# A graph layer on one core: every third one-hot of the sorted pieces is made by ACT instead of DVE

## The edit

Of the pieces ahead of the last 100, every third one-hot is made on ACT: the column offset minus key (Identity, one column per row group), then for each of the two row groups the absolute value of the count plus that offset (Abs), and over both groups the Relu of one minus that, in place. It waits for its own column and for its own Abs in between. DVE leaves these out, and TensorE waits for the one engine or the other. ACT does a quad's one-hots behind the quad's positions and index.

```diff
@@ -28,6 +28,7 @@
 PIECE_SLOTS = 12
 HOT_SLOTS = 9
 PIECE_AHEAD = 3
+ACT_HOTS = 3
 PIECE_LAG = 5
 PIECE_END = 6
 ROWS_LOADED = 4
@@ -277,6 +278,8 @@
         wkey = sb("wkey", [P, 2, CMAX])
         piece_ring = sb("piece_ring", [P, PIECE_SLOTS, GMAX, ROW])
         hot_n = sb("hot_n", [P, HOT_SLOTS, GMAX, LOC])
+        off = sb("off", [P, 2, GMAX])
+        one_col = ones_f
 
         sumT = hot_t[:, :, :, :, :].rearrange("p b g w t -> p (b g w t)").bitcast(F32)[:, 0:2 * LOC].rearrange("p (b n) -> p b n", b=2)
         vec_cols = sb("vec_cols", [P, 2, NW])
@@ -349,6 +352,9 @@
         s_index = sem("s_index")
         s_row_key = sem("s_row_key")
         s_hot_n = sem("s_hot_n")
+        s_hot_a = sem("s_hot_a")
+        s_off = sem("s_off")
+        s_apart = sem("s_apart")
         s_piece = sem("s_piece")
         s_summed = sem("s_summed")
         s_hot = sem("s_hot")
@@ -394,6 +400,14 @@
 
             s = max(o for o in range(NS) if piece0[o] <= n)
             return piece_signals(s, n - piece0[s])
+
+        def by_act(n):
+
+            return n % ACT_HOTS == ACT_HOTS - 1 and n < piece0[NS - 1] + ahead
+
+        def hots_of_act(n):
+
+            return min(n, piece0[NS - 1] + ahead) // ACT_HOTS
 
         def by_partition(ap):
             return ap.rearrange("(p w) d -> p w d", w=NW)
@@ -688,15 +702,16 @@
                 n = piece0[s] + c
                 if c == 0:
                     dve.wait_ge(s_lists, s + 1)
-                dve.wait_ge(s_piece_in[n % PIECE_SLOTS], 16 * (n // PIECE_SLOTS + 1))
-                if n >= HOT_SLOTS:
-                    dve.wait_ge(s_piece, piece_signals_at(n - HOT_SLOTS))
-                G = ROW_GROUPS[s]
-                v.scalar_tensor_tensor(out=hot_n[:, n % HOT_SLOTS, 0:G, :],
-                                       in0=iota_ps.unsqueeze(1).to_broadcast([P, G, LOC]),
-                                       scalar=wkey[:, s % 2, c:c + 1],
-                                       in1=piece_ring[:, n % PIECE_SLOTS, 0:G, KEY:ROW].to_broadcast([P, G, LOC]),
-                                       op0=ALU.add, op1=ALU.is_equal).then_inc(s_hot_n, 1)
+                if not by_act(n):
+                    dve.wait_ge(s_piece_in[n % PIECE_SLOTS], 16 * (n // PIECE_SLOTS + 1))
+                    if n >= HOT_SLOTS:
+                        dve.wait_ge(s_piece, piece_signals_at(n - HOT_SLOTS))
+                    G = ROW_GROUPS[s]
+                    v.scalar_tensor_tensor(out=hot_n[:, n % HOT_SLOTS, 0:G, :],
+                                           in0=iota_ps.unsqueeze(1).to_broadcast([P, G, LOC]),
+                                           scalar=wkey[:, s % 2, c:c + 1],
+                                           in1=piece_ring[:, n % PIECE_SLOTS, 0:G, KEY:ROW].to_broadcast([P, G, LOC]),
+                                           op0=ALU.add, op1=ALU.is_equal).then_inc(s_hot_n, 1)
                 lag = FOLD_LAG[s]
                 if c >= lag:
                     fold(s, c - lag)
@@ -900,6 +915,24 @@
                 a.activation(edge_ring[:, g % EDGE_SLOTS, :, KEY], key_f[:, g * LOAD_TILES:(g + 1) * LOAD_TILES],
                              ACT.Copy).then_inc(s_row_key, 1)
 
+            def hot_piece(s, c):
+
+                n = piece0[s] + c
+                G, k = ROW_GROUPS[s], hots_of_act(n)
+                act.wait_ge(s_lists, s + 1)
+                act.wait_ge(s_piece_in[n % PIECE_SLOTS], 16 * (n // PIECE_SLOTS + 1))
+                a.activation(off[:, k % 2, 0:G], piece_ring[:, n % PIECE_SLOTS, 0:G, KEY], ACT.Identity,
+                             bias=wkey[:, s % 2, c:c + 1], scale=-1.0).then_inc(s_off, 1)
+                if n >= HOT_SLOTS:
+                    act.wait_ge(s_piece, piece_signals_at(n - HOT_SLOTS))
+                act.wait_ge(s_off, k + 1)
+                for g in range(G):
+                    last = a.activation(hot_n[:, n % HOT_SLOTS, g, :], iota_h[:, :, 0], ACT.Abs, bias=off[:, k % 2, g:g + 1])
+                last.then_inc(s_apart, 1)
+                act.wait_ge(s_apart, k + 1)
+                a.activation(hot_n[:, n % HOT_SLOTS, 0:G, :], hot_n[:, n % HOT_SLOTS, 0:G, :], ACT.Relu,
+                             bias=one_col[:, :], scale=-1.0).then_inc(s_hot_a, 1)
+
             def copy_sum(n):
                 act.wait_ge(s_sumT, n + 1)
                 if n >= 2:
@@ -927,7 +960,9 @@
                     act.wait_ge(s_edge_last, 16)
                     a.activation(edge_last[:, KEY:ROW], key_f[:, FULL:NT], ACT.Copy).then_inc(s_row_key, 1)
                 for what, s, i in side[q] + (after if q == NQ - 1 else []):
-                    if what == "degrees":
+                    if what == "piece" and by_act(piece0[s] + i):
+                        hot_piece(s, i)
+                    elif what == "degrees":
                         ws = slice(*batches[s])
                         act.wait_ge(s_var, s + 1)
                         a.activation(rstd[0:NODE_P, 1, ws], rstd[0:NODE_P, 0, ws], ACT.Sqrt).then_inc(s_root, 1)
@@ -957,6 +992,9 @@
                 a.activation(ps_y[w % 2][0:NODE_P, 0:D], rows_b[0:NODE_P, 4, :], ACT.Identity,
                              scale=acc[0:NODE_P, w, F:SUM]).then_inc(s_bias, 1)
 
+            for c in range(ahead):
+                if by_act(piece0[NS - 1] + c):
+                    hot_piece(NS - 1, c)
             for w in range(NW):
                 bias(w)
                 copy_sum(w)
@@ -1019,7 +1057,10 @@
             def piece(s, c):
                 n = piece0[s] + c
                 many, banks = BANK_PIECES[s], len(ps_piece[s])
-                pe.wait_ge(s_hot_n, n + 1)
+                if by_act(n):
+                    pe.wait_ge(s_hot_a, hots_of_act(n + 1))
+                else:
+                    pe.wait_ge(s_hot_n, n + 1 - hots_of_act(n + 1))
                 if c % many == 0:
 
                     if c >= many * banks:
```

## The computation

```python
h = jnp.maximum(_layernorm(x, axis=-1), 0.0)
in_deg = jnp.minimum(segment_sum(ones, dst, N), 511)
out_deg = jnp.minimum(segment_sum(ones, src, N), 511)
sum3d = segment_sum(edge_attr @ W_sum + b_sum, src, N)
cent_term = sigmoid(centralities @ W_cent + b_cent)
vor_term = sigmoid(voronoi_values @ W_vor + b_vor)
out = x + h + z_in[in_deg] + z_out[out_deg] + cent_term + vor_term + sum3d
```

## Baseline

| what | value |
|---|---|
| time, median of 3 runs (lowest, highest) | 3016.93 us (3009.42, 3021.67) |
| the profiled execution: time, span | 2997.41 us, 2995.6 us |
| granted TensorE clock, mean | 0.759 |
| busy share: PE, DVE, POOL, ACT | 62%, 59%, 58%, 31% |
| 2000 to 2400 us of the span: PE, DVE, ACT, POOL busy | 271.25, 234.31, 112.74, 229.74 us; POOL x239 |
| 2700 to 2850 us (the start of the tail): PE, DVE, ACT busy | 125.02, 120.76, 25.00 us |
| chain that ended last, largest shares | another core or an unknown queue 34%, DVE 19%, PE 16%, issue 14%, ACT 8% |

### Its profile

The page is one execution under the profiler, slowest core; times in us unless marked ns, Lnnn a source line. Parts: engine busy times, 40 slices in busy tenths (PEclk is TensorE's granted clock), DMA queues, the critical chain, the costliest instruction groups (busy, mean ns, idle before and its releaser), DMA issues.

```text
span 2995.6 us, 43804 instructions
## 1 busy us (share of the span) xinstructions
PE 1849.7 (62%) x10099; PEld 1458.8 (49%) x10099; DVE 1775.1 (59%) x5652; ACT 913.8 (31%) x4498; POOL 1736.5 (58%) x1769
## 2 busy tenths in 40 slices
PE   4644445545555556566666666556666767667877
PEld 1223333333433344355555555545555656556765
DVE  6554456656666653366666566656565555556877
ACT  2322222233333433232332333323222222221133
POOL 5666556665666665655555656655555655552366
PEclk6756667676666677787787788778778778779999
DMA  4345433333333444375665555546666556666798
GB/s 126 86 135 153 118 101 103 108 101 106 103 102 102 117 120 128 110 201 166 176 181 164 166 164 166 165 134 180 174 184 166 164 158 184 178 184 185 206 271 216
DMA packets 487361, 453.18 MB, mean 151 GB/s; under 512 B 64740, under 2 KB 449910, under 8 KB 487101
## 3 DMA queue, kind: packets, MB, share of 16 engines
q1 hardware_dynamic: 417854, 314.06, 39.8%
q0 software_dynamic: 65952, 123.52, 12.6%
q10 hardware_dynamic: 3294, 12.80, 1.3%
HBM read 320.32 MB, written 129.73 MB: 150 GB/s over the span
## 4 chain that ended last, share of the span: by engine, by line
another core or an unknown queue 34%; DVE 19%; PE 16%; issue 14%; ACT 8%; POOL 3%; DMA 2%; SPq 2%; DVEq 2%; ACTq 0%; POOLq 0%
ACT junk L885 6%; PE bank L1033 5%; DVE acc L722 3%; DVE hot_dh L630 3%; DVE hot_n L695 3%; POOL sorted L542 3%; DVE hot_dl L630 2%; PE bank L979 2%; PE bank L1068 2%; PE bank L1049 2%; DVE hot_w L630 2%; SPq L434 1%; DVE gate_normed L761 1%; DVE hot_t L630 1%
## 5 line engine op out<-in xcount | busy, mean ns | idle before, releaser
L542 POOL DMA_INDIRECT sorted<-edge_ring,pos_i x1660 | 1609.4, 970 | 1114.4 <-ACT pos_i L895 563.6
L885 ACT ACTIVATE junk<-bank,mark_col 128x100 bf16<-128x100 f32 x1664 | 549.7, 342 | 1637.8 <-remote 1328.0
L1033 PE MATMUL bank<-piece_ring,hot_n 128*125 128x129 f32 x5320 | 889.5, 322 | 186.3 <-DVE hot_n L695 132.5
L1033 PEld LDWEIGHTS bank<-piece_ring,hot_n 128*125 128x125 f32 x5320 | 832.1, 230 | 275.4 <-DVE hot_n L695 162.6
L695 DVE SCALAR_TENSOR_TENSOR hot_n<-bank,wkey,piece_ring 128x250 f32<-128x250 f32 x1330 | 623.6, 470 | 5.9 <-issue 3.7
L722 DVE TENSOR_TENSOR acc<-bank,acc 125x129 f32 x1330 | 377.8, 284 | 387.4 <-remote 307.8
L1016 PE MATMUL bank<-hot_w,after_b 128*128 128x400 bf16 x416 | 181.1, 435 | 423.1 <-ACT junk L885 403.6
L1056 PE MATMUL bank<-hot_dl,hot_dh 128*125 128x100 bf16 x1661 | 208.5, 280 | 314.6 <-DVE hot_dh L630 265.2
L1056 PEld LDWEIGHTS bank<-hot_dl,hot_dh 128*125 128x125 bf16 x1661 | 183.3, 191 | 346.0 <-DVE hot_dh L630 280.9
L630 DVE TENSOR_TENSOR hot_dl<-dst_parts,bank 128x400 bf16<-128x400 bf16 x416 | 147.4, 354 | 339.6 <-remote 301.8
L885 ACT ACTIVATION_READ_ACCUMULATOR junk<-bank,mark_col 128x1 f32 x1664 | 337.2, 203 | 0.0
(11 more groups left out here) (109 smaller groups left out, 1349.3 us busy)
## 6 DMA issues: line engine op xcount, KB each, us to landing
piece_ring<-sorted SPq DMA_DIRECT2D x1330, 130.0 KB
edge_ring<-in_edge_attr_dram SPq DMA_DIRECT2D x332, 320.0 KB
sorted<-edge_ring,pos_i POOLq DMA_INDIRECT x1660
base<-in_x_dram SPq DMA_DIRECT2D x20, 560.0 KB
out_dram<-base ACTq DMA_DIRECT2D x19, 560.0 KB
out_dram<-base SPq DMA_DIRECT2D x9, 560.0 KB
base<-out_dram SPq DMA_DIRECT2D x9, 560.0 KB
edge_ring<-in_L_gnn_z_out_dram,out_i POOLq DMA_INDIRECT x100
```

The lines of the kernel that those rows point to most:

```text
L542: g.indirect_dma_start(rows, bass.IndirectOffsetOnAxis(index, 0), edge_ring[:, slot, at, :], None).then_inc(s_scatter[slot], 16)
L885: last = a.activation(junk[:, t, :], part[:, t // 2, :, t % 2], ACT.Relu, bias=mark_col[:, :], accum_out=pos_f[:, q % 4, t:t + 1])
L1033: last = t_.matmul(to, hot_n[:, n % HOT_SLOTS, k, :], piece_ring[:, n % PIECE_SLOTS, k, 0:SUM], start=(k == 0), stop=(k == ROW_GROUPS[s] - 1))
```

## Measured

The edit cost 8.1% of the run time.

The changed kernel takes 3262.4 us (median of 10 runs, 3245.93 to 3277.83), where the kernel before, run beside it, takes 3019.03 us. The ratio is 1.0805 (95% interval 1.0779 to 1.0831): 8% slower, about 243 us.

A forecast was written before the change was run, and what follows sets the result against it. The prediction took a once-per-quad chain of TensorE and ACT as the bound, not DVE. It added 185 us beside the quads, less about 10 us in the tail, net +175 us, giving 3190 us, range 3000 to 3430 us.

The forecast's parts named there:

- DVE is not the limit beside the quads: Beside the quads, DVE's one-hots take 470 ns each and it hardly idles for inputs; 193 us of relief mostly beside the chain.
- the place in ACT's program: ACT's one-hots stand behind the quad's positions and index; a third of pieces wait 1.2 us between rank and rebase.
- the chain: Once per quad, about 6.7 us: TensorE ranks, ACT makes positions while TensorE does pieces, then TensorE rebases and ranks the next.
- The price of the sequence: On ACT, per one-hot: column 205 ns, two passes of 271 ns, one of 477 ns; 1.22 us, 500 us in all.
- The share that comes out as time: Beside quads, about 380 of 410 one-hots, 460 us; part falls into stalls or is covered, 40% counts, +185 us.
- A misread quad: In the kernel before, pieces ran (2007.08) as soon as the positions were done (2007.00), with the rebase at 2009.29.
- The tail's gain: In the tail, DVE and TensorE are both near full; 30 one-hots moved off DVE give back about 10 us.
- The way to the other side: Chain stalls hide ACT's work entirely, DVE's 193 us relief shortens half its waits: about 2930 us; chance of faster 0.12.

## Afterwards

### Why the prediction was right in direction and short in size

The main cause of the outcome: TensorE waits between a quad's rank and its rebase for a one-hot that ACT begins only behind the same quad's positions, and the next rank moves with it. With ACT's one-hots made one quad earlier, and nothing else changed, the kernel took 2991.33 us, a ratio of 1.0034 to the kernel before, where the change has 1.0805; so 7.7 of the 8.05 points go with that wait.

- **That DVE is not the limit beside the quads** was right. With the 410 one-hots left out of DVE and made by nobody, the ratio was 0.9985.
- **That the place in ACT's program would put the work into the chain** was right. TensorE's idle time before the pieces rose from 186 to 969 us, 719 of it ended by ACT's Relu. ACT's same work with nobody waiting for it cost 0.3%. As the Trainium skill has it (Trainium Architecture — The Big Picture, section What this means for kernel authors), a matmul on TensorE doesn't block a copy on VectorE unless there is a semaphore between them. The runs agree for ACT: the same work on it costs 0.3% when TensorE waits for no semaphore of it, and 8% when TensorE does in this place.
- **The price of the sequence** (the column, two Abs and a Relu that make one one-hot on ACT) was put too low: 1.22 us from a column at 205 ns, two passes at 271 and one at 477. It measured 282, 392, 392 and 503 ns, 604 us of busy time and not 500, and 1.59 us from start to end with its two waits and its overlap. The rows taken for the column and the two passes were of instructions without a per-partition bias from memory; the new ones have it. The Trainium skill (ScalarE: Activation LUTs, section What ACT_TABLE_LOAD costs) gives about 280 ns plus 0.833 ns a column for an activation with one bias operand of that kind, so 282, 384 and 488 ns by an estimate from that page; the traces' 282, 392 and 503 agree within about 3%.
- **The share that comes out as time** was put at 40% of 460 us, 185 us. A sequence shortened by 1.10 us won 119 us, 28% of what was taken out; by that the length is worth some 172 us. That 185 is so near to it is luck: the sequence was put 23% too short and the share at 1.4 times what came out.
- **The step that failed by being left out** is ACT's late start. The sum counted only the time that the sequence takes. A misread quad goes with it: the prediction has the pieces of the kernel before run as soon as the positions were done (2007.08 and 2007.00 us), which leaves no new wait for the positions to count. But TensorE was busy with other products until then, and where it was not, the pieces started even ahead of ACT's work on the positions (2024.80 and 2024.84 us). With the change, TensorE also waits through what stands ahead of the one-hot in ACT's program: the positions, the index and, where one is due, a load of edge rows. With a sequence of 0.49 us the kernel still lost 4.05%, 121 us, more than twice the 53 us (28% of 380 x 0.49) that its length would bring; some 68 us are left, by extrapolation, for a sequence of no length. This is most of the distance from the predicted 3190 us to the measured 3262 us. TensorE's stops for that short sequence were 3.66 us on average, so most of each stop was not the sequence.
- **The tail's gain** of 10 us was 3.5 us in the profiled executions (247.3 to 243.8 us from the last rebase to the end).
- **The way to the other side**, that stalls hide ACT's work and DVE's relief shortens the waits, to 2930 us, asked for a relief that is worth half of 193 us (which gives 2920 us by its own terms). With DVE relieved and no one-hots made on ACT the gain was about 6 us, not clear of the noise, and the stalls did not hide a wait that stands inside them.

### What to carry to other kernels

Before work goes to an idle engine, ask where in that engine's program it would stand and what the reader does until then: ACT was busy 31% of the time and had room for some 600 us more at a cost of 0.3%, but only where nobody waited for it in the same round. In a ring of rank, positions, rebase, make such work one round ahead. And price a moved loop by its start as well as by its length: here a sequence of a third of the length kept half of the loss.

### What the runs showed of the hardware

The price of a per-partition bias on ACT: two Relu passes over the same 128x250 float32 tile, one behind the other in the run with a second Relu, took 503 ns with the bias read from a column and 412 ns without one, 91 ns apart (the second also left the scale at 1 where the first had -1). The Trainium skill (ScalarE: Activation LUTs, section What ACT_TABLE_LOAD costs) puts about 93 ns on each such operand, and the run agrees.

The one-hots on ACT (Identity, Abs and Relu) brought no table loads: the trace has 11 of them (1283 ns each), five and five at the lines of Sqrt and Sigmoid and one at the start, in the kernel before and in the changed one alike. The Trainium skill (ScalarE: Activation LUTs, section Table sets: the hidden batching unit) says that relu, identity and abs are in every set, and this trace agrees.
